# Attention queries and keys filled up with zero rows to 128 partitions, in a mixed attention and ternary MLP block

## The chip, the cores and the metric

The kernel runs on 8 cores of one Trainium2 chip. Each core takes one row of the batch, x of 1024 tokens by 128 channels in float32, and all weights. Nothing is exchanged between the cores. The metric is the time of one execution on the device in microseconds, of the slowest core; lower is better.

## The reference

For each row of the batch, the block computes

```python
x = x + layernorm(attention(layernorm(x)))
x = x + layernorm(ffn(layernorm(x)))
```

The attention has 16 heads of 8 channels, causal, with rotary position terms on q and k. Its heads are of three kinds:

```python
outs.append(_sdpa(q[:, :6], k[:, :6], v[:, :6], 1.0 / math.sqrt(HD)))          # ordinary
# hyperbolic, 4 heads: tq, tk = sqrt(1/curv + |q|^2), sqrt(1/curv + |k|^2)
inner = jnp.einsum('bhtd,bhsd->bhts', q, k) - tq * jnp.swapaxes(tk, -1, -2)
arg = jnp.maximum(-curv * inner, 1.0 + 1e-07)
scores = 1.0 / (eps + jnp.sqrt(1.0 / curv) * jnp.arccosh(arg)) + causal_bias
outs.append(_sdpa(qn, kn, v[:, 10:], math.sqrt(HD)))                            # 6 heads, q and k of unit length
```

The heads' outputs go through a projection with a bias. The MLP has 512 hidden channels with relu, and its two weight matrices are quantized to -1, 0 and 1 by their mean magnitude.

## The kernel before

**How the work is cut.** One core holds its 1024 tokens as 8 blocks of 128 (NB), in two halves of 512 (HALF, index c or i). The heads are put in 16 slots: 6 ordinary ones, 6 normed ones (together NF = 12) and 4 hyperbolic ones, in 4 groups of 4. A step is a pair of a half of the queries (512 columns or less, on and right of the diagonal) and a block of 128 keys; there are 4 + 8 steps.

**Scores in bfloat16.** Each float32 number of q and k is split into three bfloat16 parts, and the product of 8 channels becomes one matmul over 3 x 3 x 8 = 72 partitions (QK_ROWS). The ordinary heads have 3 more rows (STD_ROWS = 75), in which minus the row's maximum is added through a row of ones in KA. The hyperbolic heads have 9 rows for the product tq * tk and one more (HYP_ROWS = 82). The function qk_rows (L56) says which of these a slot uses. QA and KA are [128 partitions, 2 halves, 16 slots, 512], in bfloat16; only the first 72, 75 or 82 partitions of a slot are ever written and read.

**What TensorE does.** Four kinds of matmul matter here:
- `fill` (L632): keys of one block are the weights, up to 512 queries move, the scores of 2 or 4 heads land in psS, and ScalarE takes their exponential into Pt (L796). On the diagonal a matmul of an identity adds the mask (L635).
- `hs` (L663): the same for hyperbolic heads, into psM. VectorE takes Ut (L964) and Rt (L971) from it, and the tile then goes through six ScalarE passes (L801 to L824) with three passes of GpSimd or VectorE between them (add_root L462, distance L466, shift L473).
- `max` (L691): queries are the weights, up to 512 keys move, and VectorE takes the maximum over the keys (L1044), which makes the row maxima that `mts` and `mb` bring into QA and mB. The mask is added by L694.
- `pv` and `h_pv` (L644): V of one block, 32 columns, are the weights of each of four heads, side by side in the array, and Pt or Rt (128 rows of float32) moves. The sums land in psO, are copied by `oev` (L1122), transposed (L618) and divided (L1127, L1129).

**What sets the order.** The table ORDER (L175) lists all stages in one order, and each engine walks through that list and issues the part of each stage that is its own. Engines wait for each other by semaphores alone. psM has two banks (`misc`), psS two, and Rt four tiles. In the table `m_split` (L1086 to L1100) is the splitting of the ordinary heads' maxima, `ot` (L710, L1124) the output's transposes and division, and `c_mid` the layer norm between attention and MLP (L1166, with L948).

**The start.** SP issues the loads of x and the constants (L537 to L541), then waits for the row of ones that GpSimd fills (ones_set, L544) and issues the ones rows of KA and QA, the weights, and later the parts of q and k, which come back through DRAM in the layout of QA and KA (load_bundle, L556). GpSimd's first work is the two operations of the first layer norm (L1220, L1222), and then the memset of V and of ones_row (L1231, L1232). ScalarE's first work after its table load is identb (L789), and then the copy of xT (L830). VectorE begins with small memsets (L914 to L921), the statistics of the first half (L939, L943), the scaling of weights by the curvature (L926 to L933), the statistics of the second half, and the norm itself (L948, `a_norm`).

Of the kernel before, what the change touches and what calls it, by code (L numbers as in the profile page):

```python
# [52 lines left out]
VPAD = H * VW + 32 - VW  # L53


def qk_rows(slot):  # L56
    return HYP_ROWS if slot >= NF else STD_ROWS if slot < N_STD else QK_ROWS

# [195 lines left out]
def build(nc, x, wqkv, wproj, bproj, curv, w1, b1, w2, b2, consts, out):  # L254
    with ExitStack() as ctx:
        def sb(name, shape, dt=F32):
            return ctx.enter_context(nc.sbuf_tensor(name, shape, dt))
# [21 lines left out]
        ones_row = sb("ones_row", [NPART, HALF], BF16)  # L279
        ones = sb("ones", [P, P])  # L280
        wq_sb = sb("wq_sb", [P, 3 * C])
        wp_sb = sb("wp_sb", [P, C])
# [86 lines left out]
        v_ones = sem("v_ones")  # L369
        ones_set = sem("ones_set")  # L370
        ones_in = sem("ones_in")
        curv_inv = sem("curv_inv")
# [138 lines left out]

        def keys(slot, s, rows):
            return KA[0:rows, s // HB, slot, P * (s % HB):P * (s % HB) + P]

        def queries(slot, t0, w, rows):
            c = t0 // HALF
            return QA[0:rows, c, slot, t0 - HALF * c:t0 - HALF * c + w]

# [14 lines left out]
        def _(e):  # L533
# [9 lines left out]

            held(e, ones_set, 1)  # L544
            for i in range(2):
                e.dma_start(KA[M_ROW:STD_ROWS, i, 0:N_STD, :], ones_row[:, :].unsqueeze(1).broadcast_to([NPART, N_STD, HALF])
                            ).then_inc(ones_in, 16)
                for A in (QA, KA):
                    e.dma_start(A[ONE_ROW:HYP_ROWS, i, NF:H, :], ones_row[0:1, :].unsqueeze(1).broadcast_to([1, N_HYP, HALF])
                                ).then_inc(ones_in, 16)  # L550
# [58 lines left out]
        def _(e):  # L609
# [11 lines left out]
            def fill(n, hr):  # L621
# [6 lines left out]
                for h in range(*hr):  # L628
                    slot = G * g + h
                    rows = qk_rows(slot)  # L630
                    o = scores_of(i, hr[1] - hr[0], w)[:, h - hr[0], :]
                    last = nc.tensor.matmul(o, keys(slot, s, rows), queries(slot, t0, w, rows),  # L632
                                            start=True, stop=not diag, skip_group_check=True)
# [20 lines left out]
            def unit(u):  # L654
                what = u[0]
                bank_free(e, u)
                if what == "hs":
# [3 lines left out]
                    for h in range(nh):  # L661
                        slot = NF + h0 + h
                        last = nc.tensor.matmul(misc(u)[:, w * h:w * h + w], keys(slot, STEPS[k][1], HYP_ROWS),  # L663
                                                queries(slot, t0, w, HYP_ROWS), start=True, stop=True, skip_group_check=True)
                    last.then_inc(misc_full, 1)
# [16 lines left out]
                elif what == "max":  # L682
                    _, s0, ns, tb, kh, kn = u
                    e.wait_ge(kb_set, 1)
                    for g in range(s0 // G, (s0 + ns - 1) // G + 1):
                        group_ready(e, g, tb // HB)
                    rows = QK_ROWS if s0 < N_STD else HYP_ROWS
                    for s in range(s0, s0 + ns):
                        o = misc(u)[:, kn * (s - s0):kn * (s - s0) + kn]
                        diag = kh == tb // HB  # L690
                        last = nc.tensor.matmul(o, queries(s, P * tb, P, rows), KA[0:rows, kh, s, 0:kn],  # L691
                                                start=True, stop=not diag, skip_group_check=True)
# [93 lines left out]
        def _(e):  # L786
            e.preload_act_table_set("natural_log_exp_and_others")
            e.wait_ge(first_in, 3 * 16)
            nc.scalar.activation(identb, ident, ACT.Identity).then_inc(identb_set, 1)  # L789
# [122 lines left out]
        @block.vector  # L912
        def _(e):
            nc.vector.memset(mhalf[:, :], -0.5)  # L914
            nc.vector.memset(epsln[:, :], EPS_LN)
# [297 lines left out]
        def _(e):  # L1213
            neg = e.to_reg(NEG)
            e.wait_ge(fills_set, 1)

# [121 lines left out]
```

## Time and profile before

| | |
|---|---|
| time, median of 3 runs | 282.25 us (280.73 to 282.35) |
| the profiled execution's own time | 280.73 us |
| its span, slowest core (core 3) | 278.9 us |
| spans of the 8 cores | 267.7 to 278.9 us |
| mean granted TensorE clock of the 8 cores | 0.746 to 0.813 |
| TensorE busy (matmuls) | 205.2 us, 74% |
| VectorE busy | 210.9 us, 76% |
| ScalarE busy | 173.4 us, 62% |
| GpSimd busy | 150.5 us, 54% |
| chain of waits | PE 40%, DVE 35%, issue 7%, DMA 7%, SP's queue 4%, ACT 3%, POOL 3% |
| matmuls of L632, L663, L691 | 144, 48, 120 |

The span runs from the first to the last instruction of a core; 1.8 us of the execution's time lie around it. The granted clock is given as a share of TensorE's full 2.4 GHz. The chain of waits is followed back from the last instruction, at each step to what released it, so its shares say where time would have to go. A busy share of an engine is a mean over stretches with different limits. The profiler calls the engines PE (TensorE), PEld (its weight loads), DVE (VectorE), ACT (ScalarE), POOL (GpSimd) and SP.

### The profile page before, as it was taken

The numbers are of one execution on the slowest core, as the hardware profiler recorded it, in microseconds if no ns is written. First come the engines' busy times: TensorE is split into PE (matmuls) and PEld (weight loads), VectorE is DVE, ScalarE is ACT, GpSimd is POOL, SyncE is SP. The second block draws the span as 40 slices with busy tenths as digits, with TensorE's granted clock in tenths as the row PEclk, the third lists the DMA queues.
The fourth block names the chain that finished last, engine by engine and source line by source line (L and its number), as shares of the span: only waits on it lengthen the run. The fifth ranks groups of instructions, "written<-read, shape, count | busy, mean of one in ns | idle before, by whom it ended". The sixth has DMA issues, their size and how long they took to land.

```text
span 278.9 us, 3613 instructions; the slowest of 8 cores (267.7 to 278.9 us)
## 1 busy us (share of the span) xinstructions
PE 205.2 (74%) x1114; PEld 88.1 (32%) x1114; DVE 210.9 (76%) x430; ACT 173.4 (62%) x189; POOL 150.5 (54%) x136
## 2 busy tenths in 40 slices
PE   0394233898499998939967899979758839897883
PEld 0232120432142342304222243233215223263562
DVE  3558842789985489998899797686984887677765
ACT  2124540559694699955779988577492924996141
POOL 2545379078680990684363669914182766046322
PEclk9999555557655599985995555575995978997688
DMA  6031436441004000000000000000000000000011
GB/s 145 32 95 17 123 112 226 139 139 42 0 13 148 12 4 0 0 2 2 1 2 0 0 1 2 1 0 0 2 1 2 2 0 0 2 0 0 1 40 38
DMA packets 6356, 9.39 MB, mean 34 GB/s; under 512 B 886, under 2 KB 5342, under 8 KB 5762
## 3 DMA queue, kind: packets, MB, share of 16 engines
q1 hardware_dynamic: 6338, 9.16, 11.4%
q8 instruction: 10, 0.16, 0.2%
q14 instruction: 8, 0.07, 0.1%
HBM read 6.82 MB, written 2.24 MB: 32 GB/s over the span
## 4 chain that ended last, share of the span: by engine, by line
PE 40%; DVE 35%; issue 7%; DMA 7%; SPq 4%; ACT 3%; POOL 3%; POOLq 0%; DVEq 0%; ACTq 0%
DVE mx L1044 10%; PE psO L644 9%; PE psS L632 7%; PE psM L691 7%; DVE Rt L971 6%; PE psM L618 4%; PE psM L663 4%; DMA KA<-k_parts 3%; DVE xn L948 2%; DMA x<-x 2%; PE psM L671 2%; DVE mm L1091 2%; PE psM L738 2%; DMA terms<-hnT 2%; DVE mres L1095 2%
## 5 line engine op out<-in xcount | busy, mean ns | idle before, releaser
L796 ACT ACTIVATE Pt<-psS 128x1024 f32<-128x1024 f32 (+2 forms) x60 | 55.1, 936 | 35.7 <-PE psS L635 19.5
L1044 DVE TENSOR_REDUCE mx<-psM 128x1 f32<-128x512 f32 (+4 forms) x96 | 59.6, 652 | 12.8 <-PE psM L694 5.9
L691 PE MATMUL psM<-KA,QA 72*128 72x512 bf16 (+7 forms) x120 | 45.8, 420 | 20.4 <-DVE mx L1044 9.0
L632 PE MATMUL psS<-QA,KA 72*128 72x512 bf16 (+7 forms) x144 | 47.6, 406 | 1.5 <-ACT Pt L796 1.5
L473 POOL TENSOR_TENSOR Rt<-Rt,mB 128x2048 f32<-128x2048 f32 (+3 forms) x10 | 39.2, 3928 | 15.5 <-DVE mB L1084 10.5
L644 PE MATMUL psO<-Pt,V 128*32 128x512 f32 (+3 forms) x288 | 40.2, 634 | 1.5 <-ACT Pt L796 0.7
L466 POOL TENSOR_SCALAR Rt<-Rt,rcv 128x512 f32<-128x512 f32 (+3 forms) x40 | 28.4, 710 | 21.4 <-ACT Rt L809 18.8
L462 POOL TENSOR_TENSOR Rt<-Rt,early 128x2048 f32<-128x2048 f32 (+1 forms) x5 | 20.4, 4083 | 30.8 <-ACT Rt L805 30.8
L691 PEld LDWEIGHTS psM<-KA,QA 72*128 72x128 bf16 (+1 forms) x120 | 13.1, 111 | 61.0 <-DVE mx L1044 29.5
L801 ACT ACTIVATE Rt<-Rt 128x2048 f32<-128x2048 f32 (+3 forms) x12 | 17.8, 1480 | 20.1 <-DVE Rt L971 20.1
L663 PE MATMUL psM<-QA,KA 82*128 82x512 bf16 (+3 forms) x48 | 18.8, 446 | 10.3 <-issue 8.2
L462 POOL TENSOR_TENSOR Rt<-Rt,Ut 128x1536 f32<-128x1536 f32 (+2 forms) x6 | 18.8, 3132 | 12.0 <-ACT Rt L805 11.9
L964 DVE TENSOR_SCALAR early<-psM 128x512 f32<-128x512 f32 x20 | 13.3, 686 | 13.8 <-PE psM L663 13.6
L632 PEld LDWEIGHTS psS<-QA,KA 72*128 72x128 bf16 (+1 forms) x144 | 16.3, 118 | 20.5 <-issue 11.5
L635 PE MATMUL psS<-kb,identb 128*128 128x128 bf16 x96 | 22.5, 259 | 0.0
L694 PE MATMUL psM<-kb,identb 128*128 128x128 bf16 x80 | 20.3, 273 | 0.0
L809 ACT ACTIVATE Rt<-Rt 128x2048 f32<-128x2048 f32 (+3 forms) x12 | 17.7, 1475 | 2.8 <-POOL Rt L462 2.8
L813 ACT ACTIVATE Rt<-Rt 128x2048 f32<-128x2048 f32 (+3 forms) x12 | 17.8, 1481 | 0.9 <-DVE Rt L466 0.4
L824 ACT ACTIVATE Rt<-Rt 128x2048 f32<-128x2048 f32 (+3 forms) x12 | 17.8, 1482 | 0.7 <-POOL Rt L473 0.7
L805 ACT ACTIVATE Rt<-Rt 128x2048 f32<-128x2048 f32 (+3 forms) x12 | 17.7, 1478 | 0.0
L817 ACT ACTIVATE Rt<-Rt 128x2048 f32<-128x2048 f32 (+3 forms) x12 | 17.6, 1474 | 0.0
L971 DVE SCALAR_TENSOR_TENSOR Rt<-early 128x2048 f32<-128x2048 f32 (+1 forms) x6 | 16.9, 2809 | 0.0
(143 smaller groups left out, 340.9 us busy)
## 6 DMA issues: line engine op xcount, KB each, us to landing
QA<-q_parts SPq DMA_DIRECT2D x12, 192.0 KB
KA<-k_parts SPq DMA_DIRECT2D x12, 192.0 KB
q_parts<-sp SPq DMA_DIRECT2D x2, 384.0 KB, 6.3
k_parts<-sp SPq DMA_DIRECT2D x2, 384.0 KB, 6.8
x<-x SPq DMA_DIRECT2D x2, 256.0 KB, 3.9
w_sb<-w SPq DMA_DIRECT2D x2, 256.0 KB, 2.8
Rt<-consts SPq DMA_DIRECT2D x1, 384.0 KB, 5.6
out<-x SPq DMA_DIRECT2D x1, 256.0 KB, 2.3
```

What stands on the lines that cost most here:

```text
L462: engine.tensor_tensor(tile(k), tile(k), Ut[k % 2][:, :, 0:span(k)[1]], ALU.add).then_inc(pass_done_by, 1)
L466: last = engine.tensor_scalar(tile(k)[:, h, :], tile(k)[:, h, :], rcv[:, h:h + 1], EPS_HYP, ALU.mult, ALU.add)
L473: engine.tensor_tensor(tile(k), tile(k), mB[:, :, t0 - HALF * c:t0 - HALF * c + w], ALU.subtract).then_inc(sub_done[place("shift", k)], 1)
L632: last = nc.tensor.matmul(o, keys(slot, s, rows), queries(slot, t0, w, rows), start=True, stop=not diag, skip_group_check=True)
L635: last = nc.tensor.matmul(o[:, 0:P], identb, mask_kq, start=False, stop=True, skip_group_check=True)
L644: last = nc.tensor.matmul(psO[32 * h:32 * h + 32, int(g == HYP_GROUP), o:o + w], V[:, s, VW * (G * g + h):VW * (G * g + h) + 32], tile[:, ...
L663: last = nc.tensor.matmul(misc(u)[:, w * h:w * h + w], keys(slot, STEPS[k][1], HYP_ROWS), queries(slot, t0, w, HYP_ROWS), start=True, stop ...
L691: last = nc.tensor.matmul(o, queries(s, P * tb, P, rows), KA[0:rows, kh, s, 0:kn], start=True, stop=not diag, skip_group_check=True)
L694: last = nc.tensor.matmul(o[:, kn - P:kn], identb, mask_qk, start=False, stop=True, skip_group_check=True)
L796: nc.scalar.activation(Pt[:, n % PR, hr[0]:hr[1], 0:w], scores_of(i, hr[1] - hr[0], w), ACT.Exp).then_inc(s_free[i % 2], 1)
L971: nc.vector.scalar_tensor_tensor(Rt[:, k % RR, :, 0:w], u_t, 2.0, u_t, ALU.add, ALU.mult).then_inc(v2_ready, 1)
L1044: nc.vector.tensor_reduce(mx[:, kh, i0:i0 + ns, tb], misc(u)[:, 0:ns * kn].rearrange("p (s k) -> p s k", s=ns), AX.X, ALU.max).then_inc(fr ...
```

## The change

All matmuls that read QA and KA now read all 128 partitions, and partitions that no part of q, k or the extra rows is written to hold zeros. For that, GpSimd fills all of QA with zeros as its first instruction, 8192 four-byte words in each partition, and ScalarE fills the upper half of KA (partitions 64 to 127, again 8192 words) from a column of zeros that VectorE sets first. SP waits for both before it issues the first transfers into KA and QA. Partitions 64 to 71 of KA, and those above that hold data, are then written by the same transfers as before. The results stay the same, since a zero in both operands adds nothing.

```diff
-def qk_rows(slot):
-    return HYP_ROWS if slot >= NF else STD_ROWS if slot < N_STD else QK_ROWS
...
+        zero = sb("zero", [P, 1])
...
-        def keys(slot, s, rows):
-            return KA[0:rows, s // HB, slot, P * (s % HB):P * (s % HB) + P]
-
-        def queries(slot, t0, w, rows):
+        def keys(slot, s):
+            return KA[:, s // HB, slot, P * (s % HB):P * (s % HB) + P]
+
+        def queries(slot, t0, w):
             c = t0 // HALF
-            return QA[0:rows, c, slot, t0 - HALF * c:t0 - HALF * c + w]
+            return QA[:, c, slot, t0 - HALF * c:t0 - HALF * c + w]
...
             held(e, ones_set, 1)
+            held(e, qa_padded, 1)
+            held(e, ka_padded, 1)
...
-                    last = nc.tensor.matmul(o, keys(slot, s, rows), queries(slot, t0, w, rows),
+                    last = nc.tensor.matmul(o, keys(slot, s), queries(slot, t0, w),
...
-                        last = nc.tensor.matmul(misc(u)[:, w * h:w * h + w], keys(slot, STEPS[k][1], HYP_ROWS),
-                                                queries(slot, t0, w, HYP_ROWS), start=True, stop=True, skip_group_check=True)
+                        last = nc.tensor.matmul(misc(u)[:, w * h:w * h + w], keys(slot, STEPS[k][1]),
+                                                queries(slot, t0, w), start=True, stop=True, skip_group_check=True)
...
-                        last = nc.tensor.matmul(o, queries(s, P * tb, P, rows), KA[0:rows, kh, s, 0:kn],
+                        last = nc.tensor.matmul(o, queries(s, P * tb, P), KA[:, kh, s, 0:kn],
...
             e.preload_act_table_set("natural_log_exp_and_others")
+            e.wait_ge(zero_set, 1)
+            pad = KA[P // 2:P, :, :, :].rearrange("p i h t -> p (i h t)").bitcast(F32)
+            nc.scalar.activation(pad, zero[P // 2:P, :].broadcast_to([P // 2, H * HALF]), ACT.Identity).then_inc(ka_padded, 1)
             e.wait_ge(first_in, 3 * 16)
...
         def _(e):
+            nc.vector.memset(zero[:, :], 0.0).then_inc(zero_set, 1)
             nc.vector.memset(mhalf[:, :], -0.5)
...
             neg = e.to_reg(NEG)
+            nc.gpsimd.memset(QA[:, :, :, :].rearrange("p i h t -> p (i h t)").bitcast(F32), 0.0).then_inc(qa_padded, 1)
             e.wait_ge(fills_set, 1)
```

GpSimd at the start of the program, in the kernel before: after four constants come the two operations of each half's first layer norm (vare_a, rstd_a), and then the fills of V and the row of ones.

```order
4 L1330 MEMSET const-uint8-127 128x1
5 L1212 UNCONDITIONAL_BRANCH
6 L1220 ISA
7 L1220 TENSOR_TENSOR vare_a<-mv_a,epsln 128x4
8 L1222 TENSOR_TENSOR rstd_a<-vare_a,mhalf 128x4
...
11 L1231 MEMSET V 128x1336
12 L1232 MEMSET ones_row 3x512
```

The same place in the changed kernel:

```order
4 L1335 MEMSET const-uint8-127 128x1
5 L1216 UNCONDITIONAL_BRANCH
6 L1219 MEMSET QA 128x8192
7 L1225 ISA
8 L1225 TENSOR_TENSOR vare_a<-mv_a,epsln 128x4
9 L1227 TENSOR_TENSOR rstd_a<-vare_a,mhalf 128x4
...
12 L1236 MEMSET V 128x1336
```

The fill of QA stands ahead of everything that GpSimd does for the first layer norm; what follows keeps its order. All line numbers below the diff's places are 5 higher here.

ScalarE at the start, before: the table load, identb (the bfloat16 identity), and the copies of xT and V out of the matmuls' banks.

```order
0 L785 UNCONDITIONAL_BRANCH
1 L787 ACT_TABLE_LOAD
2 L789 ACTIVATE identb<-kc 128x128
3 L830 ACTIVATE xT<-psM 128x512 x2
4 L836 ACTIVATE V<-psM 128x16x8 x5
```

And in the changed kernel:

```order
0 L785 UNCONDITIONAL_BRANCH
1 L787 ACT_TABLE_LOAD
2 L790 ACTIVATE KA<-zero 64x8192
3 L792 ACTIVATE identb<-kc 128x128
4 L833 ACTIVATE xT<-psM 128x512 x2
```

The fill of KA stands between the table load and identb. TensorE's instructions stand in the same order in both kernels, with the same output shapes.

## Rows read from the trace of the kernel before

**Rows 1.** The page's 40 slices: granted TensorE clock in tenths.

```profile
PEclk9999555557655599985995555575995978997688
```

**Rows 2.** Spans and mean granted clock of the slowest and the fastest core.

```profile
core 3: 278.9 us, clock 0.746
...
core 5: 267.7 us, clock 0.810
```

**Rows 3.** Chain of waits, core 3 and core 5: start us, us, what.

```profile
169.53 0.85 PE psS L632 x2
...
99.88 0.43 PE psS L632 x2
```

**Rows 4.** Core 3, stretch: us, PE, PEld, DVE, ACT, POOL busy, clock, DMA, GB/s.

```profile
164.00:178.00 14.00, 14.00 (x58) 5.00 (x57) 9.82 (x18) 11.84 (x10) 14.00 (x4) 0.50 0.01 2
```

**Rows 5.** TensorE's groups by form, 164 to 178 us: count, busy us, mean ns, idle before.

```profile
L691 PE MATMUL psM<-KA,QA 72*128 72x512 bf16 x6 | 3.6, 630 | 0.0
L632 PE MATMUL psS<-QA,KA 75*128 75x512 bf16 x6 | 3.2, 634 | 0.0
```

**Rows 6.** The same from 178 to 181.5 us, the largest group.

```profile
L644 PE MATMUL psO<-Pt,V 128*32 128x512 f32 x8 | 1.9, 1062 | 0.0
```

**Rows 7.** Work by stage of the program, core 3 (columns as in rows 4).

```profile
78.40:99.40 21.00, 20.55 (x115) 7.39 (x113) 12.61 (x25) 14.43 (x16) 13.54 (x13) 0.57 0.19 57
...
165.00:187.90 22.90, 20.83 (x87) 7.36 (x86) 17.37 (x24) 16.79 (x13) 17.29 (x4) 0.57 0.00 1
...
210.00:217.20 7.20, 6.74 (x46) 4.08 (x46) 3.20 (x13) 2.91 (x4) 1.66 (x3) 0.60 0.01 2
217.20:278.90 61.70, 46.45 (x294) 25.42 (x294) 44.85 (x117) 34.78 (x49) 27.85 (x37) 0.85 0.03 9
```

**Rows 8.** The first of these stages on core 1.

```profile
80.10:95.00 14.90, 14.24 (x115) 6.32 (x113) 12.41 (x25) 14.13 (x16) 10.69 (x12) 0.90 0.29 81
```

**Rows 9.** Three of these stages on core 5.

```profile
78.80:95.20 16.40, 15.43 (x115) 6.57 (x113) 12.35 (x24) 14.15 (x16) 12.22 (x12) 0.84 0.24 73
...
161.00:178.60 17.60, 13.15 (x83) 4.64 (x84) 15.82 (x25) 16.27 (x13) 17.60 (x4) 1.00 0.01 2
...
200.90:206.30 5.40, 4.30 (x46) 2.68 (x46) 3.28 (x13) 2.80 (x4) 1.24 (x2) 1.00 0.01 2
```

**Rows 10.** Core 3, three stretches at the low clock (columns as in rows 4).

```profile
126.00:133.00 7.00, 7.00 (x36) 3.31 (x34) 5.89 (x9) 3.83 (x4) 3.21 (x2) 0.50 0.00 2
...
185.00:191.50 6.50, 6.40 (x22) 2.62 (x24) 4.32 (x11) 4.79 (x4) 0.00 (x0) 0.51 0.00 0
...
57.00:62.00 5.00, 4.48 (x20) 1.91 (x20) 4.33 (x9) 2.21 (x2) 3.20 (x1) 0.50 0.49 155
```

**Rows 11.** Start of core 3 in order of time, then two groups: ScalarE, GpSimd.

```profile
4.89 0.20 POOL L1220 TENSOR_TENSOR vare_a<-mv_a,epsln 128x4 f32<-128x4 f32 x1 [4.46 <-DVE mv_a L943]
5.16 1.01 POOL L1222 TENSOR_TENSOR rstd_a<-vare_a,mhalf 128x4 f32<-128x4 f32 x1
...
7.89 0.87 DVE L939 BATCH_NORM_STATS2 st_a<-x 128x6 f32<-128x128 f32 x4 [0.97 <-DMA x<-x]
...
9.16 1.08 DVE L948 TENSOR_SCALAR xn<-x,mv_a,rstd_a 128x128 f32<-128x128 f32 x4
...
10.57 1.21 POOL L1231 MEMSET V<- 128x1336 f32 x1
...
10.66 1.20 DVE L948 TENSOR_SCALAR xn<-x,mv_a,rstd_a 128x128 f32<-128x128 f32 x1 [0.42 <-POOL rstd_a L1222]
...
11.51 0.60 ACT L830 ACTIVATE xT<-psM 128x512 f32<-128x512 f32 x1 [4.79 <-PE psM L618]
...
11.72 0.67 POOL L1232 MEMSET ones_row<- 3x512 bf16 x1
...
L824 ACT ACTIVATE Rt<-Rt 128x2048 f32<-128x2048 f32 x6 | 11.5, 1910 | 0.7 <-POOL Rt L473 0.7
...
L473 POOL TENSOR_TENSOR Rt<-Rt,mB 128x2048 f32<-128x2048 f32 x6 | 28.7, 4796 | 10.5 <-DVE mB L1084 10.5
```

More of the change, by code:

```diff
@@ L370, in build @@
         ones_set = sem("ones_set")
+        zero_set = sem("zero_set")
+        qa_padded = sem("qa_padded")
+        ka_padded = sem("ka_padded")
         ones_in = sem("ones_in")
@@ L629, in fill @@
                     slot = G * g + h
-                    rows = qk_rows(slot)
                     o = scores_of(i, hr[1] - hr[0], w)[:, h - hr[0], :]
-                    last = nc.tensor.matmul(o, keys(slot, s, rows), queries(slot, t0, w, rows),
+                    last = nc.tensor.matmul(o, keys(slot, s), queries(slot, t0, w),
                                             start=True, stop=not diag, skip_group_check=True)
@@ L686, in unit @@
                         group_ready(e, g, tb // HB)
-                    rows = QK_ROWS if s0 < N_STD else HYP_ROWS
                     for s in range(s0, s0 + ns):
```

## The prediction

> **What bounds the kernel now.** I read the spans of the cores first, then the page's busy slices, the chain of waits, the work of single stretches, and last the same stage of the program on different cores. No engine is busy throughout: TensorE is listed at 205.2 us, VectorE at 210.9 of 278.9 us. The chain gives PE 40% and DVE 35%. Most of this PE share is a matter of clock: the slices show it at 0.5 in long stretches and near 1 in others [rows 1], that is 1.2 and 2.4 GHz, and the core with the lower mean clock takes 11.2 us longer, 278.9 against 267.7 us, for the same instructions [rows 2]. In the chain two 512-column score matmuls stand at 0.85 us at the low clock and at 0.43 us at the high one [rows 3].
>
> What do the low stretches do? From 164 to 178 us TensorE is busy 14.00 of 14 us and the clock stays at 0.50 [rows 4]; the largest groups are score and maximum matmuls over 72 and 75 rows [rows 5]. In the next 3.5 us the largest is P·V over 128 rows and four column groups, 1.9 us of 3.5 [rows 6], and from 182 us the clock is high. The next rise, at 195 us, has the same ahead of it (8 P·V matmuls of 1.9 us). So the low clock stays while 72- to 82-row matmuls fill TensorE, and rises behind matmuls over 128 rows. I read this as: rows that a matmul doesn't use don't count as work for the clock. Whether rows of zeros count as used no row shows; the mask matmuls and the transposes have an identity of 128 rows, nearly all zeros, as one operand and stand in stretches at 1.0 too, which is a weak sign for it.
>
> The rule that speaks against this change is in the Trainium skill, "TensorE: Matmul & The Clock Gate", Part 1, "What's actually happening": the clock follows how busy the array has been lately. By busy time alone, padding changes nothing; by my reading it does. The 14.00 of 14 us at 0.50 [rows 4] bears the plain rule out badly, and it is rival B below.
>
> **The change part by part.**
>
> *Matmuls.* All matmuls of L632, L663 and L691 run over 128 rows instead of 72, 75 or 82. Their number, order and columns stay. I take nothing for a single one at a given clock: in the stretch from 164 us the 72-row and the 75-row form of 512 columns read 630 and 634 ns [rows 5]. All the gain is the clock that is granted.
>
> *Stretches that other cores already run at the high clock.* The bounds of these windows are the starts of the same VectorE instructions on each core. From the first split of maxima (L1100) to the first reciprocal (L1127): 21.0 us on core 3 at 0.57 [rows 7], 14.9 us on core 1 at 0.90 [rows 8]: 6.1 us. From the second such reciprocal to a later one: 22.9 us at 0.57 [rows 7], 17.6 us at 1.00 on core 5 [rows 9]: 5.3 us. From the last split (L1100) to the first L948 of c_mid: 7.2 us at 0.60, 5.4 us at 1.00 [rows 7, 9]: 1.8 us. Sum 13.2 us. What is late next is seen in the same rows: ACT 14.13 of 14.9 us, POOL 17.60 of 17.6 us. So these stretches can't shrink further.
>
> *Stretches that are low on every core because the work after an idle gap can't lift the clock.* Here I let the stretch shrink to the busy time of the engine next in line. 126 to 133 us: DVE 5.89 of 7 us, 1.1 us. 185 to 191.5 us: DVE 4.32 of 6.5 us, 2.2 us. 57 to 62 us: DVE 4.33 of 5 us, 0.7 us [rows 10]. Sum 4.0 us. The clock still falls in each gap and needs some work before it rises, so I take 3.2 us, with 0 as the lower end. The upper end adds the closing stretch, 61.7 us at 0.85 [rows 7], that is 18.5 us low. At the rate of the second stretch above (5.3 of 22.9, or 0.23) this is 4.3 us, and the end is 8.3 us. I don't count the 4.3, since its gaps come from the layer norm chains.
>
> *The fill of QA on GpSimd,* 8192 float32 words in each partition. Nearest row: the memset of V, 1336 words in 1.21 us, or 0.91 ns a word, so 7.4 us, from 0.8 to 8.2 us [rows 11]. Behind it on GpSimd stand the two steps of the first layer norm; they ran from 4.89 to 6.17 us, 1.3 us. They now end at 9.5 us, and their user, L948, began at 9.16: 0.3 us late. There is a second way: L948 took 1.20 us where GpSimd's memset of V lay beside it, and ended with it [rows 11]; alone it takes some 0.3. VectorE's copies and scalings for the curvature, some 0.4 us of work, stand ahead of the second half's statistics. If they wait in this way until 8.2, the statistics begin at 8.6 and not at 7.89 [rows 11]: 0.7 us on the path to the first transposes. I take 0.7. The ends: 0 if the memset is a little faster; by the memset of ones_row, 512 elements in 0.67 us, it takes 10.7 us, which gives 3.6 us; by the tensor_tensor of L473, 2048 in 4.80 us, it takes 19.2 us and the shift is about 12 us.
>
> The row above is one of a wait behind a GpSimd instruction. "SBUF — State Buffer", "Who interferes with whom", of the Trainium skill states a lock of the port pair for a whole instruction, for copies and tensor_scalar in two-port modes; the 1.20 us agrees.
>
> *The fill of KA on ScalarE,* 8192 words over 64 partitions. By an activation of 2048 words in 1.91 us it takes 7.6 us, from the end of the table load at 2.0 to 9.6 us. Its next user on the path is the copy of xT at 11.51 us [rows 11]: hidden with 1.9 us to spare, and a rate of 0.60 us for 512 would cost 0.1 us. The wait for zero_set is for VectorE's first memset. If that is held behind GpSimd's fill until 8.2, ACT ends at 15.8 and xT is late by 4.3 us. I cost it at nothing, since both start together and DVE's is short.
>
> *The waits of SP.* It stood until ones_set at 12.4 us in any case, and both fills are done before; behind it are the ones rows, constants and the parts. 0 us.
>
> *Slowest of eight.* The time is that of the slowest core, and the clock still falls in idle gaps, at other places on each core. I add 1.0 us.
>
> **Sum.** 278.9 − 13.2 − 3.2 + 0.7 + 1.0 = 264.2 us of span; with the 1.8 us around the span (280.73 − 278.9), 266.0 us. The profiled execution was the shortest of three; their median is 282.25. Check from the other side: core 5 has most of the first sum already, so 267.7 − 1.5 (its 16.4 us against 14.9 in the first stretch [rows 8, 9]) − 3.2 + 0.7 = 263.7 us of span.
>
> **Rivals.**
> A, the forecast, 266.0 us.
> B, the clock doesn't count rows, or not rows of zeros: only the fills are left, 280.7 + 0.7 = 281.4 us. For it: nothing before shows a matmul over rows of pure zeros in both operands. Against it: the 14 us above.
> C, the clock rises but a power limit takes part of it back. In what I read, only 0.5 and 1.0 are granted. If it were granted 0.8 in the stretches now at 1.0, I let half of the 13.2 and of the 3.2 us be kept: 280.7 − 8.2 + 0.7 + 1.0 = 274.2 us. The Trainium skill has such a limit in the same page, "Seeing it yourself": 13/16 of the clock once three cores of a die run dense matmuls, except with all-zero operands.
> D, slower: GpSimd's fill runs at the rate of its tensor_tensor, the first layer norm waits for it until about 20 us, and the whole chain shifts by 12 us. With the clock unchanged that is 293 us; it is slower as soon as the shift is over the clock's gain, and with the full gain it is 277 us. The same memset instruction at 0.91 ns a word speaks against it.
>
> **How the numbers follow.** A 0.80, B 0.10, C 0.05, D 0.05. A and C are faster by over 1%. B lies within 1% of 282.25, which is about what a measurement of this kernel can tell from no change. Of D I put all on slower; B has 0.01 on slower and 0.01 on faster. So faster 0.86, same 0.08, slower 0.06. The range: down to 266.0 − 5.1 (the upper end of the second term) − 0.7 (no delay at the start) − 1.0 (no slower core) = 259, and 3 us more because the first term's stretches may hand on engines that are less behind: 256; up to 274 for C and for the ones_row rate. B is left out.
>
> **What would show it.** Right: mean clock of all cores at 0.85 or more; the stretch from 165 us at 1.00 and 17.6 us long on every core; L632, L663 and L691 with unchanged counts at 128 rows; a clock that rises sooner after 120 us. Memset QA near 7.4 us and the first L948 of a1 no later than 11.5 us. Wrong: a long low stretch with TensorE full of 128-row matmuls (B); granted values other than 0.5 and 1 (C); the first transposes after 13 us (D). If the clock is up and the time isn't, VectorE's and ScalarE's waits for TensorE were covered by another engine.

## The result, and the profile after

The changed kernel takes 282.79 us (median of 12 runs, 281.83 to 285.31), the kernel before 282.26 us (13 runs). The ratio is 1.0156, 95% interval 1.0079 to 1.0234, where 266.0 us was forecast. It compares only those executions in which no die lagged behind the other and the time was near the kernel's shortest, so it isn't the 1.002 of the two medians. These numbers leave open whether the kernel is 1.6% slower or unchanged. It isn't faster, and none of the forecast 16 us is seen. The profiled execution took 282.71 us, with a span of 280.9 us on core 5.

Spans and mean granted clock of three of the eight cores; the other five lie at 278.1 to 280.6 us:

```profile
core 4: 268.7 us, clock 0.824
core 5: 280.9 us, clock 0.832
...
core 7: 267.8 us, clock 0.817
```

From the page, the busy time of each engine, the shares of the chain, and one group:

```profile
PE 183.4 (65%) x1114; PEld 83.0 (30%) x1114; DVE 222.1 (79%) x431; ACT 180.3 (64%) x190; POOL 158.8 (57%) x137
...
DVE 46%; PE 26%; issue 9%; DMA 7%; SPq 4%; ACT 3%; POOL 3%; POOLq 0%; DVEq 0%; ACTq 0%
...
L466 DVE TENSOR_SCALAR Rt<-Rt,rcv 128x512 f32<-128x512 f32 (+1 forms) x8 | 16.5, 2124 | 3.2 <-ACT Rt L812 3.2
```

The clock rose: 0.807 to 0.832 on the eight cores against 0.746 to 0.813, the slices at 0.5 [rows 1] went from 16 to 6 of 40, TensorE's busy time fell from 205.2 to 183.4 us, and its share of the chain from 40% to 26%. The time isn't gone from the span, though. VectorE's share of the chain went from 35% to 46%, and the last group shows a new cost: eight instructions of the distance pass, four over 512 and four over 256 columns, that take 2124 ns in the mean.

To find the place, I cut the span at the starts of the same VectorE instructions, as the prediction did (the splits L1104, the reciprocals L1131 and the first L952 of c_mid; before: L1100, L1127, L948). The last column is an experiment of below. Durations in us:

| stretch | before, core 3 | after, core 5 | after, core 4 | two waits added, core 0 |
|---|---|---|---|---|
| start to first split | 78.4 | 80.4 | 79.4 | 80.0 |
| to first reciprocal | 21.0 | 14.7 | 14.8 | 14.8 |
| to second split and reciprocal | 25.8 | 25.7 | 25.7 | 25.7 |
| to third split | 34.8 | 32.2 | 33.7 | 32.4 |
| to the reciprocal behind it | 5.0 | **17.7** | 5.0 | 5.0 |
| to the next reciprocal | 20.0 | 16.5 | 15.5 | 15.8 |
| to fourth split | 25.0 | 24.8 | 24.1 | 24.8 |
| to c_mid | 7.2 | 6.3 | 7.5 | 6.3 |
| to the end | 61.8 | 62.7 | 62.9 | 62.8 |

Core 5 gains 6.3 + 2.6 + 3.5 + 0.2 + 0.9 = 13.5 us on core 3 of before, and gives 2.0 (start) + 12.7 + 0.9 back. The 12.7 us stand in one stretch, on cores 0, 1, 2, 3, 5 and 6. Cores 4 and 7 don't have them.

The changed kernel, core 5, windows (columns as in [rows 4]; they answer to [rows 7] and, the last, to [rows 10]):

```profile
80.40:95.10 14.70, 13.02 (x115) 5.89 (x112) 12.37 (x24) 14.04 (x16) 10.53 (x12) 0.99 0.30 82
...
153.00:170.70 17.70, 5.45 (x34) 2.45 (x26) 17.67 (x11) 5.10 (x4) 13.78 (x3) 0.60 0.00 0
170.70:187.20 16.50, 13.36 (x74) 4.63 (x74) 14.46 (x21) 14.57 (x12) 4.55 (x1) 0.84 0.01 1
...
218.20:280.90 62.70, 46.19 (x294) 26.20 (x289) 44.30 (x117) 34.78 (x49) 27.29 (x37) 0.85 0.03 9
126.00:133.00 7.00, 5.34 (x41) 1.95 (x38) 6.70 (x10) 6.09 (x7) 4.77 (x4) 1.00 0.01 2
```

In the second row VectorE is "busy" 17.67 of 17.70 us with only 11 instructions, while TensorE works 5.45 us and ScalarE 5.10. What VectorE does there, in order of time on core 5 (start, us, engine, line):

```profile
153.03 0.20 DVE L1104 TENSOR_TENSOR msp<-mres,msp 128x8 bf16<-128x8 f32 x1
...
153.92 1.90 ACT L812 ACTIVATE Rt<-Rt 128x2048 f32<-128x2048 f32 x1
...
154.91 0.68 DVE L1088 COPY mB<-psM 128x512 f32<-128x512 f32 x1
...
155.73 13.78 POOL L473 TENSOR_TENSOR Rt<-Rt,mB 128x2048 f32<-128x2048 f32 x3 [3.41 <-DVE mB L1088]
...
155.85 14.34 DVE L466 TENSOR_SCALAR Rt<-Rt,rcv 128x512 f32<-128x512 f32 x4
...
170.22 1.91 ACT L816 ACTIVATE Rt<-Rt 128x2048 f32<-128x2048 f32 x1 [12.60 <-DVE Rt L466]
```

The same place on core 4:

```profile
153.62 0.20 DVE L1104 TENSOR_TENSOR msp<-mres,msp 128x8 bf16<-128x8 f32 x1
...
154.06 1.90 ACT L812 ACTIVATE Rt<-Rt 128x2048 f32<-128x2048 f32 x1
...
155.54 0.69 DVE L1088 COPY mB<-psM 128x512 f32<-128x512 f32 x1
...
156.48 1.65 DVE L466 TENSOR_SCALAR Rt<-Rt,rcv 128x512 f32<-128x512 f32 x4
```

And in the kernel before, core 3:

```profile
159.92 0.20 DVE L1100 TENSOR_TENSOR msp<-mres,msp 128x8 bf16<-128x8 f32 x1
...
160.36 1.90 ACT L809 ACTIVATE Rt<-Rt 128x2048 f32<-128x2048 f32 x1
...
161.84 0.69 DVE L1084 COPY mB<-psM 128x512 f32<-128x512 f32 x1
...
162.66 6.16 POOL L473 TENSOR_TENSOR Rt<-Rt,mB 128x2048 f32<-128x2048 f32 x1 [3.91 <-DVE mB L1084]
162.78 1.65 DVE L466 TENSOR_SCALAR Rt<-Rt,rcv 128x512 f32<-128x512 f32 x4
```

Two engines become ready at the same moment here. GpSimd's shifts of steps 4 to 7 (L473) wait for the last copy of the hyperbolic maxima (mB), and VectorE issues its own distance pass of step 7 (L466) two instructions behind that copy. Before, VectorE's pass takes 1.65 us and GpSimd's first shift 6.16 us, that is 1.65 more than the 4.5 us of the others. After, on six cores, it is the other way round: the pass takes 14.34 us. ScalarE stands 12.60 us, since it needs the pass, and VectorE's later instructions, and TensorE behind them, stand too.

What tips it is seen in the rows as well. The pass also needs ScalarE's arccosh of step 7 (L812; before: L809). Before, it ends at 162.26 us, 0.27 before the end of the mB copy (162.53). On core 4 it is the same, 155.96 against 156.23. On core 5 it ends at 155.82, 0.23 us behind the end of the copy (155.59). VectorE reached the third split 0.45 us sooner against ScalarE (L1104 to L812: 0.89 us on core 5, 0.44 on core 4 and before), and the clock goes with it: in the 10 us ahead of the third split the granted clock is 0.67 on the six cores with the long pass, 0.50 on cores 4 and 7 and on all eight of before. So it is TensorE's higher clock in this place that moved VectorE forward; that is inferred, from a division that holds on every core. The start of the pass, counted from the end of the copy, is 0.246 to 0.248 us on the cores with the short pass and 0.256 to 0.261 us on the six others; GpSimd's shift starts 0.13 us after the copy on all of them.

### The profile page after: what moved, and what is told of

It is laid out like the page before. It is cut to its first block, busy times and chain, and to the rows that moved or that the text cites. A ratio compares the mean times of both kernels' runs of the same rounds, so it can differ in the third digit from the quotient of the medians.

```text
span 280.9 us, 3618 instructions; the slowest of 8 cores (267.8 to 280.9 us)
## 1 busy us (share of the span) xinstructions
PE 183.4 (65%) x1114; PEld 83.0 (30%) x1114; DVE 222.1 (79%) x431; ACT 180.3 (64%) x190; POOL 158.8 (57%) x137
## 4 chain that ended last, share of the span: by engine, by line
DVE 46%; PE 26%; issue 9%; DMA 7%; SPq 4%; ACT 3%; POOL 3%; POOLq 0%; DVEq 0%; ACTq 0%
DVE mx L1048 11%; DVE Rt L975 8%; DVE Rt L466 6%; PE psM L691 5%; PE psS L633 4%; PE psO L645 4%; DMA KA<-k_parts 4%; DVE mm L1095 3%; PE psM L620 3%; DVE xn L952 2%; PE psM L664 2%; DMA x<-x 2%; PE psM L747 2%; PE psM L672 2%; DVE Ut L968 2%
## 5 line engine op out<-in xcount | busy, mean ns | idle before, releaser
L691 PE MATMUL psM<-KA,QA 128*128 128x512 bf16 (+3 forms) x120 | 41.5, 379 | 27.3 <-DVE mx L1048 10.8
L473 POOL TENSOR_TENSOR Rt<-Rt,mB 128x2048 f32<-128x2048 f32 (+3 forms) x10 | 40.1, 4013 | 22.2 <-ACT Rt L820 15.4
L633 PE MATMUL psS<-QA,KA 128*128 128x512 bf16 (+3 forms) x144 | 42.8, 373 | 1.4 <-ACT Pt L799 1.3
L466 POOL TENSOR_SCALAR Rt<-Rt,rcv 128x512 f32<-128x512 f32 (+3 forms) x40 | 29.5, 739 | 22.1 <-ACT Rt L812 19.5
L645 PE MATMUL psO<-Pt,V 128*32 128x512 f32 (+3 forms) x288 | 33.4, 535 | 1.5 <-ACT Pt L799 0.7
L664 PE MATMUL psM<-QA,KA 128*128 128x512 bf16 (+3 forms) x48 | 16.3, 389 | 23.6 <-DVE mx L1048 13.9
L691 PEld LDWEIGHTS psM<-KA,QA 128*128 128x128 bf16 x120 | 12.5, 105 | 61.0 <-DVE mx L1048 31.6
L636 PE MATMUL psS<-kb,identb 128*128 128x128 bf16 x96 | 21.2, 248 | 0.0
L633 PEld LDWEIGHTS psS<-QA,KA 128*128 128x128 bf16 x144 | 15.3, 110 | 17.6 <-issue 7.9
L812 ACT ACTIVATE Rt<-Rt 128x2048 f32<-128x2048 f32 (+3 forms) x12 | 17.7, 1476 | 2.8 <-POOL Rt L462 2.8
L466 DVE TENSOR_SCALAR Rt<-Rt,rcv 128x512 f32<-128x512 f32 (+1 forms) x8 | 16.5, 2124 | 3.2 <-ACT Rt L812 3.2
L694 PE MATMUL psM<-kb,identb 128*128 128x128 bf16 x80 | 18.1, 249 | 0.0
L808 ACT ACTIVATE Rt<-Rt 128x2048 f32<-128x2048 f32 (+3 forms) x12 | 17.7, 1478 | 0.0
L820 ACT ACTIVATE Rt<-Rt 128x2048 f32<-128x2048 f32 (+3 forms) x12 | 17.6, 1475 | 0.0
```

Source lines behind the costliest of these rows:

```text
L466: last = engine.tensor_scalar(tile(k)[:, h, :], tile(k)[:, h, :], rcv[:, h:h + 1], EPS_HYP, ALU.mult, ALU.add)
L473: engine.tensor_tensor(tile(k), tile(k), mB[:, :, t0 - HALF * c:t0 - HALF * c + w], ALU.subtract).then_inc(sub_done[place("shift", k)], 1)
L633: last = nc.tensor.matmul(o, keys(slot, s), queries(slot, t0, w), start=True, stop=not diag, skip_group_check=True)
L636: last = nc.tensor.matmul(o[:, 0:P], identb, mask_kq, start=False, stop=True, skip_group_check=True)
L645: last = nc.tensor.matmul(psO[32 * h:32 * h + 32, int(g == HYP_GROUP), o:o + w], V[:, s, VW * (G * g + h):VW * (G * g + h) + 32], tile[:, ...
L691: last = nc.tensor.matmul(o, queries(s, P * tb, P), KA[:, kh, s, 0:kn], start=True, stop=not diag, skip_group_check=True)
```

## The experiments

Twelve kernels were run, each beside the kernel before on the same chip. My theory after the result: the clock's gain is there, and the collision of the distance pass with the shifts costs 12.7 us of it. The rival: the stretch is long for some other reason (ScalarE, or the clock in it), and the padded matmuls gave little.

**1. Let VectorE go first.** GpSimd's first shift of the second half waits until the pass is done.

```diff
+                    if u[1] == HB:
+                        e.wait_ge(h_dist["vector"], 1)
                     shift(nc.gpsimd, u[1])
```

> The changed kernel, with one wait more: GpSimd's first shift of the second half (step 4, L473) waits until VectorE's distance pass of step 7 (L466, four tensor_scalar) is done. Theory 1 (lock): the clock gain is there, and is given back in one place, where GpSimd's three shifts in a row keep VectorE's distance pass waiting, 14.3 us instead of 1.65 on six of eight cores. Then L466 takes 1.65 us on all cores, the spans of all cores are 266 to 269 us, the time is about 270 us, 4.5% under the changed kernel and 4% under the one before. Theory 2 (the clock gain isn't worth anything, the long pass only fills a time in which the rest would wait for another engine): L466 is short and the time stays at 278 us or more.

Measured: 272.78 us (270.66 to 275.97) against 282.57 us before, ratio 0.9589 (0.9476 to 0.9701). The pass takes 1.65 to 1.68 us and the stretch 5.0 us on all cores. Spans are 264.5 to 268.2 us, but 271.2 on core 5. The theory holds, and 6.8 us to the forecast are left.

**2. The wait alone**, in the kernel before.

> The kernel before with the same wait alone. Theory 1: in the profile of before no core loses the race, so the wait adds at most the 1.65 us of the distance pass, less what GpSimd has in hand; the time is 280 to 284 us. If it comes out under 277 us, then unprofiled runs of the kernel before lose the race too, and the wait and not the padding carries what e1_hold gains.

Measured: 282.31 us, ratio 0.9945 (0.9866 to 1.0024). The wait by itself gives nothing that can be measured; what it gives in run 1 it gives because of the padding.

**3. The fills alone.** The changed kernel, with the matmuls over 72, 75 and 82 rows again.

> The changed kernel with both fills and their waits, but every matmul over 72, 75 or 82 rows as before. Theory 1 (rows that a matmul declares set the clock): mean clocks fall back to 0.75 to 0.81, the first half of the distance passes' race is won again on all cores, and the time is that of before plus 0.2 to 1 us, 282 to 284 us. Rival (the fills and the shift of the start change the order of events by themselves): the long L466 is seen here too, at a clock under 0.81.

Measured: 282.56 us against 282.57 us, clock 0.751 to 0.788. Five of eight cores have the first stretch at 20.8 to 21.0 us again, as core 6:

```profile
79.30:100.10 20.80, 20.34 (x115) 7.36 (x113) 12.56 (x24) 14.36 (x16) 13.38 (x13) 0.58 0.20 58
```

The fills cost nothing that can be measured, and the clock's gain is the rows'. The rule weighed in the prediction ("TensorE: Matmul & The Clock Gate", Part 1, "What's actually happening", of the Trainium skill: the clock follows how busy the array has been) doesn't do here if busy means busy time: 20.34 of 20.8 us at 0.58 in this run, 13.02 of 14.70 us at 0.99 in the changed kernel.

**4. The pass on GpSimd**, so that VectorE can't be held.

```diff
-    "distance": [0, 0, 0, 0, 0, 0, 0, 1, 0, 0, 1, 0],
+    "distance": [0, 0, 0, 0, 0, 0, 0, 0, 0, 0, 1, 0],
```

> The changed kernel with the distance pass of step 7 given to GpSimd, whose order then puts it ahead of the first shift. Theory 1: no pass of 14.3 us is left on VectorE, but GpSimd has 3 us more work (four of its L466 at 0.75 to 0.84 us) in a stretch in which it is the fullest engine, so 272 to 276 us, 1 to 3 us above e1_hold. If it is at e1_hold's time, GpSimd had the 3 us in hand.

Measured: 280.29 us, ratio 0.9961 (0.9934 to 0.9988). A miss. The core 4 of this kernel in order of time:

```profile
155.70 8.97 POOL L473 TENSOR_TENSOR Rt<-Rt,mB 128x2048 f32<-128x2048 f32 x2 [3.40 <-DVE mB L1088]
...
164.77 2.99 POOL L466 TENSOR_SCALAR Rt<-Rt,rcv 128x512 f32<-128x512 f32 x4
167.79 1.91 ACT L816 ACTIVATE Rt<-Rt 128x2048 f32<-128x2048 f32 x1 [10.19 <-POOL Rt L466]
```

VectorE is free of the lock, but in GpSimd's own order the pass stands behind two shifts. Step 7 waits 10.19 us where it waited 12.60. I had left out that queue. The stretches from the third split to the later reciprocal take 31.0 us together here, 34.2 in the changed kernel (core 5) and 20.8 in run 1. So most of the cost is the lateness of step 7's pass, and less of it VectorE's own blocking.

**5. Tip the kernel before.** One memset of a 128x1 tile (0.06 us) ahead of the pass on VectorE, nothing padded.

```diff
+                    if u[1] == 7:
+                        nc.vector.memset(epsb[:, :], EPS_HYP)
                     distance(nc.vector, u[1])
```

> The kernel before, with one memset of 128x1 (0.06 us) on VectorE ahead of the distance pass of step 7. Theory 1 (a race of some ten ns for a lock): VectorE reaches the pass some 30 ns later, GpSimd has the port pair first, and holds it for three shifts: L466 takes over 14 us on all eight cores, and the time is 10 to 13 us longer than before, some 292 us. Rival (the long pass comes from something that the high clock does, such as a later ScalarE tile): 0.06 us cost 0.06 us, the time is that of before.

Measured: 292.16 us, ratio 1.0306 (1.0183 to 1.0429). All eight cores now have a pass of 14.46 us. Core 0:

```profile
162.65 13.91 POOL L473 TENSOR_TENSOR Rt<-Rt,mB 128x2048 f32<-128x2048 f32 x3 [3.92 <-DVE mB L1084]
162.77 4.80 DVE L466 TENSOR_SCALAR Rt<-Rt,rcv 128x512 f32<-128x512 f32 x1
162.78 0.06 DVE L1193 MEMSET epsb<- 128x1 f32 x1
```

So the collision needs neither the padding nor the clock: the kernel before stood some 10 ns (starts of 0.248 and 0.256 us after the copy) from a loss of 10 us.

**6. Ones in place of zeros** in the unused rows of QA (those of KA stay zero), with the wait of run 1.

> e1_hold with the unused rows of QA filled with ones (bfloat16 1.0 in every place) and those of KA still with zeros, so the products added are 1 x 0. Theory: the clock goes by the rows that a matmul spans, whatever they hold; mean clocks 0.81 to 0.86 and 270 to 274 us as in e1_hold. If data counts (a power limit), the clocks are lower or another level than 0.5 and 1.0 is granted, and the time is longer.

Measured: 272.12 us, ratio 0.9678 (0.9622 to 0.9734), clock 0.817 to 0.848: as with zeros. What the unused rows of one operand hold makes no difference that shows here.

**7. 96 rows**, with the wait.

> e1_hold with all these matmuls over 96 rows instead of 128 (the fills stay). Theory (the share of the array's rows counts): mean clocks between those of e3_fills_only (0.75 to 0.79) and e1_hold (0.81 to 0.86), some 0.79 to 0.83, and a time between them, 273 to 279 us. Rival (any matmul over 64 rows and not in full counts alike, or only 128 counts): the time of e1_hold or that of the fills alone.

Measured: 275.54 us, ratio 0.9764 (0.9713 to 0.9815), clock 0.804 to 0.819: between.

**8. Move GpSimd's start instead.** The changed kernel with a memset of a 128x1 tile ahead of GpSimd's first shift, and no wait.

> The changed kernel, with one memset of 128x1 (0.1 us) on GpSimd ahead of its first shift of the second half. Theory 1 (whoever reaches the port pair first, by some ten ns): GpSimd reaches it 0.03 to 0.1 us later, VectorE's distance pass is first on all cores and takes 1.65 us, and the time is that of e1_hold, 270 to 274 us. Rival (only the full hold behind the pass helps, since GpSimd's shifts are already queued): the pass stays at 14.3 us, 282 us.

Measured: 285.28 us, ratio 1.011 (1.0023 to 1.0197), a miss: four cores (1, 2, 5, 7) still have the long pass. Core 0, short, and core 1, long:

```profile
155.09 1.83 POOL L1306 MEMSET ptiny<- 128x1 f32 x1 [3.90 <-DVE mB L1089]
155.15 21.67 POOL L474 TENSOR_TENSOR Rt<-Rt,mB 128x2048 f32<-128x2048 f32 x4
155.23 1.65 DVE L467 TENSOR_SCALAR Rt<-Rt,rcv 128x512 f32<-128x512 f32 x4
...
155.91 0.10 POOL L1306 MEMSET ptiny<- 128x1 f32 x1 [3.39 <-DVE mB L1089]
155.97 13.79 POOL L474 TENSOR_TENSOR Rt<-Rt,mB 128x2048 f32<-128x2048 f32 x3
156.06 14.37 DVE L467 TENSOR_SCALAR Rt<-Rt,rcv 128x512 f32<-128x512 f32 x4
```

On core 0 the memset itself stands for the 1.65 us of the pass, so it takes part in the same exclusion and can't serve as a delay. The outcome still goes with the start on VectorE (at 0.246 to 0.248 us after the copy the pass is short, at 0.253 us and more long), though the shift moved from 0.132 to 0.163 us. It goes with the clock ahead of the third split too: 0.67 on the four cores with the long pass, 0.50 on the others. This shift of time didn't mend it; the wait of run 1 did.

**9 and 10. One kind of matmul padded, with the wait of run 1:** first only the maxima (L691), then only the scores (L633, L664).

> The changed kernel with GpSimd's wait, and only the maximum matmuls (L691) over 128 rows; score and hyperbolic matmuls over 72, 75 and 82 as before. Theory (every matmul adds to the clock by the rows that it spans, so the gain adds up from its parts): the maximum matmuls are 120 of 312, most of them in the stretch between the first split and the first reciprocal and in that from 165 us; the time lies between 272.8 us (all padded) and 282.3 us (none), at 276 to 279 us, and the stretch of the first split shrinks on most cores. Rival (a matmul kind counts alone, all or nothing): one of this run and its twin gives the full 272 to 273 us and the other none, 281 to 283 us.

> The twin: GpSimd's wait, score and hyperbolic matmuls (L633, L664) over 128 rows, the maximum matmuls (L691) over 72 and 82 as before. Theory: between as well, at 274 to 278 us, nearer to all padded since these are 192 of 312 matmuls. Rival (all or nothing by kind): 272 to 273 us or 281 to 283 us.

Measured: maxima alone 281.53 us, ratio 1.0041 (0.9969 to 1.0112); scores alone 273.68 us, ratio 0.9707 (0.9662 to 0.9752). The first is a miss. With the maxima alone three cores still have 19.3 to 20.7 us in the first stretch, core 1 at 0.58; with the scores alone all eight have 14.8 to 15.4 us, and the time is 0.3 us under the range of its theory. Windows of the two kernels, core 1 and core 4:

```profile
79.20:100.00 20.80, 20.35 (x116) 7.39 (x113) 12.61 (x25) 14.46 (x16) 13.35 (x12) 0.58 0.21 58
```

```profile
80.00:94.90 14.90, 14.21 (x116) 6.39 (x113) 12.36 (x24) 14.18 (x16) 10.61 (x12) 0.89 0.28 81
```

The parts don't add up, since the time is that of the slowest core: it takes only one stretch at the low clock on one core. The score matmuls carry most of the gain.

**11. One instruction in place of four** for the pass: a tensor_tensor over 2048 columns, which leaves out the addition of 1e-6; no wait added. In the changed kernel two views of lines L466 and L473, core 5, 155 to 171 us, had shown this (min, median and max of the durations in ns, first and last start):

```profile
L466 DVE TENSOR_SCALAR Rt<-Rt,rcv x4: 474/4694/4714, 155.9 to 169.7; 128x512 f32<-128x512 f32 x4
...
L473 POOL TENSOR_TENSOR Rt<-Rt,mB x3: 4516/4672/4679, 155.7 to 164.8; 128x2048 f32<-128x2048 f32 x3
```

Of the four, three take one shift each, and the last 474 ns. At each end of a shift VectorE gets one instruction in, while GpSimd begins the next shift and holds it off again.

```diff
-                    distance(nc.vector, u[1])
+                    k = u[1]
+                    factor = rcv[:, :].unsqueeze(2).broadcast_to([P, N_HYP, span(k)[1]])
+                    nc.vector.tensor_tensor(tile(k), tile(k), factor, ALU.mult).then_inc(h_dist["vector"], 1)
```

> The changed kernel without any added wait; VectorE's pass for the distance of step 7 is one tensor_tensor over all 2048 columns in place of four tensor_scalar of 512 (it leaves out the addition of 1e-6). Theory: at each end of a shift GpSimd lets exactly one of VectorE's waiting instructions through before its next shift, so four instructions wait three shifts (14.3 us) and one waits one. Where VectorE comes behind the first shift, the pass should take one shift and its own 2.2 us, 6.5 to 7 us, the stage from the third split to the second reciprocal some 10 us instead of 17.7, and the time lie at 274 to 277 us. Rival (VectorE waits until GpSimd has nothing queued): the pass takes 14 to 16 us on those cores and the time stays at 282 us. On cores where VectorE comes first it takes 2.2 us.

Measured: 277.27 us, ratio 0.9782 (0.9719 to 0.9845), 0.3 us above its range. Core 0, which comes second, and core 5, which comes first:

```profile
154.40 15.56 POOL L473 TENSOR_TENSOR Rt<-Rt,mB 128x2048 f32<-128x2048 f32 x3 [3.41 <-DVE mB L1088]
154.52 6.54 DVE L1198 TENSOR_TENSOR Rt<-Rt,rcv 128x2048 f32<-128x2048 f32 x1
...
153.40 2.27 DVE L1198 TENSOR_TENSOR Rt<-Rt,rcv 128x2048 f32<-128x2048 f32 x1
```

6.54 us is one shift (4.5) and the pass; the stretch takes 9.9 us instead of 17.7 on the five cores where the pass comes second. One of VectorE's instructions gets through per shift, and the rival (it waits for the whole of GpSimd's queue) falls. "SBUF — State Buffer", "Who interferes with whom", of the Trainium skill says that the engine which issues first has the shared pair for the whole instruction. The 4.5 us per wait agree; that the lock is one instruction long makes the number of VectorE's instructions count. By the starts in the trace the engine that has the pair isn't always the first: where the pass is short, GpSimd's shift starts 0.13 us after the copy and the pass 0.25.

**12. A second wait.** In run 1 the slowest core had 20.2 us in the stretch to the next reciprocal, the others 15.8. Its timeline and that of core 3 at L975 (v2 of step 8), core 3 first:

```profile
156.89 20.08 POOL L473 TENSOR_TENSOR Rt<-Rt,mB 128x2048 f32<-128x2048 f32 x4 [5.29 <-DVE Rt L466]
...
169.01 3.58 DVE L975 SCALAR_TENSOR_TENSOR Rt<-early 128x2048 f32<-128x2048 f32 x1
...
156.71 18.03 POOL L473 TENSOR_TENSOR Rt<-Rt,mB 128x2048 f32<-128x2048 f32 x4 [5.75 <-DVE Rt L466]
...
170.38 6.50 DVE L975 SCALAR_TENSOR_TENSOR Rt<-early 128x2048 f32<-128x2048 f32 x1
```

On core 3 L975 is there before the third shift ends and goes in between; on core 5 it comes 0.2 us after the start of the fourth and waits for all of it. Besides run 1's wait, the fourth shift now waits for L975:

```diff
+                    if u[1] == 7:
+                        e.wait_ge(v2_ready, 9)
```

> The changed kernel with two waits on GpSimd: the first of the four shifts waits for VectorE's distance pass (as in the run with one wait), and the fourth for VectorE's v2 of step 8 (L975). Theory (what kept the run with one wait at 271.2 us on its slowest core was the same collision at L975, which stood 6.50 us behind the fourth shift there, and 3.58 us on the other cores): the stage from the second reciprocal to the fourth split is 15.8 us on every core, no core has 20.2, and the time is 267.5 to 270 us. Rival (that core was late for another reason, such as the clock): one core or more still shows 20 us in that stage, and the time stays at 272 to 273 us.

Measured: 271.3 us (269.35 to 272.69, 6 runs), ratio 0.9603 (0.9551 to 0.9654). The stretch is 15.8 us and L975 3.57 to 3.58 us on every core, and the spans of the profiled execution (269.35 us) are 264.7 to 267.5 us. The mechanism is as expected, and the time is 1.3 us above its range. By the intervals it can't be told from run 1.

## Why the prediction was wrong, point by point

- **The reading of the clock was right.** Rows that a matmul doesn't span don't count. The granted clock is up on every core, and runs 3, 6, 7 and 10 tie it to the rows: not to the fills, not to what the rows hold, and in part at 96 rows. Rivals B and C fall: matmuls over zero rows are at 0.99 and 1.00 (windows above), and 1.00 is granted while all eight cores run. The mean clock was to be 0.85 or more on all cores; it is 0.807 to 0.832, and 0.811 to 0.856 in run 1.
- **The failed step is "What is late next is seen in the same rows".** I read POOL 17.60 of 17.6 us [rows 9] as a floor for that stretch. It was the sign that GpSimd had a queue of shifts which VectorE has to pass at the right moment. The stretch ahead of it (from the third split to the reciprocal) didn't appear in my sum, as it was 5.0 us on every core. It became 17.7 us, +12.7. I took windows of equal work from other cores and so took over their order of the two engines, though the change moves the moment at which each becomes ready.
- **I had named the rule and used it in the wrong place.** The lock of the port pair was priced for the fill at the start, where it cost nothing, and for none of the L466 and L975 that stand beside L473.
- **The 5.3 us of the second item weren't the clock's alone.** The kernel before already had such a collision in that stretch, on three cores. Core 3 of before, then core 5 of before, GpSimd's four shifts and VectorE's L971 (v2 of step 8, the L975 of run 12):

```profile
162.66 19.63 POOL L473 TENSOR_TENSOR Rt<-Rt,mB 128x2048 f32<-128x2048 f32 x4 [3.91 <-DVE mB L1084]
...
179.41 5.03 DVE L971 SCALAR_TENSOR_TENSOR Rt<-early 128x2048 f32<-128x2048 f32 x1
...
158.75 21.70 POOL L473 TENSOR_TENSOR Rt<-Rt,mB 128x2048 f32<-128x2048 f32 x4 [3.90 <-DVE mB L1084]
...
172.49 3.57 DVE L971 SCALAR_TENSOR_TENSOR Rt<-early 128x2048 f32<-128x2048 f32 x1
```

  On core 3 L971 comes 1.6 us after the fourth shift has started (177.77) and gets in at its end; on core 5 it comes ahead of the end of the third (173.91) and goes in between. Cores 0, 3 and 4 of before are of the first kind and take 20.0 us to the next reciprocal, the five others are of the second and take 15.5. The clock from the second shift to the fourth is 0.50 on the three and 1.00 on the five, so it still sets who is late, but the step of 4.5 us is in part the lock's. An estimate from core 3: at the 2.28 us that L971 takes alone it would have ended 2.8 us sooner, and 1.7 us are left to the lateness itself. I had called the whole difference clock. Whether run 12's second wait gains something in the kernel before, without any padding, no run shows.
- **The first term, by its parts.** First stretch: 6.1 forecast, 6.0 to 6.3 measured. Second: 5.3 forecast to the later reciprocal; to the next one 3.5 on core 5 after, and 4.2 with both waits. Third: 1.8 forecast, 0.9 measured (7.2 to 6.3), and on core 4 of after −0.3. Core 5 of before reached 5.4 us there [rows 9]; none of the changed kernel's eight does.
- **The second term** (3.2): the stretch from 126 us is 6.70 us of VectorE in 7.00 at a clock of 1.00, which fits the stretch before the third split, 1.1 to 2.7 us shorter on the eight cores. The closing stretch, left out of the sum, is 0.9 to 1.1 us longer in the cores shown, at an unchanged clock of 0.85.
- **The start** (+0.7): the fills took 6.92 and 7.03 us, where 7.4 and 7.6 were estimated, and both were hidden. The start of core 5:

```profile
0.79 6.92 POOL L1219 MEMSET QA<- 128x8192 f32 x1 [0.36 <-POOLq L1335]
...
2.02 7.03 ACT L790 ACTIVATE KA<-zero 64x8192 f32<-64x8192 f32 x1
...
8.34 0.18 DVE L930 RECIPROCAL icv<-cv 128x4 f32<-128x4 f32 x1 [2.71 <-DMA kc<-consts]
...
9.14 0.87 DVE L943 BATCH_NORM_STATS2 st_a<-x 128x6 f32<-128x128 f32 x4 [0.31 <-DMA x<-x]
...
11.64 1.08 PE L620 MATMUL psM<-kc,xn 128*128 128x128 f32 x4 [11.64 <-DVE xn L952]
```

  VectorE's small operations came after the fill (8.34 us), and its statistics waited for x. Over all cores the first split starts at 77.4 to 80.4 us, before at 78.2 to 81.2 (three of them are in [rows 7 to 9]). Run 3 has the fills and no loss. Rival D falls.
- **Where the forecast's time is, with both collisions taken out** (core 0 of run 12 against core 3 of before): +1.6 − 6.2 − 2.4 − 4.2 − 0.2 − 0.9 + 1.0 = −11.3 us of span, against −14.7 forecast. 1.6 of the 3.4 us is the start of that core, and the −4.2 us hold the collision of before at L971, so not all of the −11.3 us is the clock's.
- My last sentence in the prediction ("if the clock is up and the time isn't") named the right place to look, ScalarE's wait, but the wrong engine. It isn't TensorE that was covered by another. VectorE was locked out.

Open: why the closing stretch is 61.2 us on some cores and 62.7 to 62.9 on others, in most of the kernels run, and what sets the 5.4, 6.3 or 7.2 us ahead of c_mid. That the 10 ns at the start of the pass decide is shown by runs 5 and 8 as a correlation of starts and outcome on every core; what decides between the two engines isn't seen itself.

## What to carry to other kernels

Before pricing a change that speeds up one engine, list the places where VectorE and GpSimd both become ready within a few tenths of a microsecond for passes over SBUF: a speed-up moves them against each other, and VectorE, where it lost, paid a whole instruction of GpSimd for each of three of its own. When two cores differ in a stretch, look for the order of the two engines in it before calling the difference clock. An explicit wait that lets the short pass go first cost nothing that shows in the kernel before (0.9945), and turned a change without a gain into one of −4%. And of matmuls with few rows it is worth looking at the granted clock: filling 72 rows up to 128 cost nothing for the fills, and with the order held it took some 10 us off the time (282.57 to 272.78), by the clock and by fewer cores on which L975 comes late (one of eight in the profile of run 1, five in that of run 2).

## What the runs showed of the hardware that was not expected

- A VectorE instruction that waits for a GpSimd tensor_tensor gets in at the end of that one, and the next of VectorE's waits again: 4673, 4714, 4714 and 474 ns for four instructions of 468 ns (after, core 5), and 6.54 us for one of 2.27 us (run 11).
- Which engine is first isn't simply the one that the trace shows starting first. GpSimd's shift starts 0.13 us after the copy and VectorE's pass 0.25, and VectorE is first all the same up to 0.248 us, and second from 0.253 us.
- A GpSimd memset of a 128x1 tile can be held off too: 1.83 us beside a pass of 1.65 us (run 8).
- The granted clock depends on the rows that matmuls span (72 to 82: 0.751 to 0.788 in run 3, 0.746 to 0.813 in the kernel before; 96: 0.804 to 0.819; 128: 0.811 to 0.856 in run 1), and not on whether the rest is zeros or ones (0.817 to 0.848). All of these are means over a core's span.
